# First maxima ahead of the gate's scores in the last stage, and a mask added by TensorE in self-attention

## The edit

It has two parts. In the last stage, TensorE's products for the queries and keys of item 1 and the first maxima of step 1 move ahead of the gate's scores; ScalarE keeps the queries of item 1 one place earlier, and VectorE keeps the keys of item 1 between the maxima of step 0 and those of step 1. In self-attention, TensorE adds -1e30 to the diagonal of each tile's scores with a second, accumulating product of the identity with a 128x128 diagonal matrix; VectorE no longer adds a mask and takes the maxima from PSUM, and ScalarE reads the exponentials' input from PSUM. The constant `no_self` shrinks from 512 to 128 columns. The list `RISES` of semaphore counts is the same but for the order of its entries.

```diff
@@ _CONSTS
-           ("no_self", HALF * T)]
+           ("no_self", P)]
@@ tensor, self_attention
                         b = t // HALF
-                        mm = pe.matmul(XY(it)[:, b, t % HALF * T:(t % HALF + 1) * T],
-                                       lhsT=s_qT[it][:, t * P:(t + 1) * P], rhs=s_kT[it][:, b * T:(b + 1) * T],
-                                       start=True, stop=True)
+                        k = t % HALF
+                        pe.matmul(XY(it)[:, b, k * T:(k + 1) * T], lhsT=s_qT[it][:, t * P:(t + 1) * P],
+                                  rhs=s_kT[it][:, b * T:(b + 1) * T], start=True, stop=False)
+                        mm = pe.matmul(XY(it)[:, b, k * T + k * P:k * T + (k + 1) * P], lhsT=ident, rhs=K("no_self"),
+                                       start=False, stop=True)
                     mm.then_inc(*S["s_scores"].up(now))
@@ tensor, heads_and_experts
                 first_maxima(now, 0)
+                pe.wait_ge(*S["q_kept"].at(now, ITEMS + 1))
+                queries(now, 1, 1)
+                pe.wait_ge(*S["m_k_kept"].at(now, 1))
+                keys(now, 1, 2)
+                first_maxima(now, 1)
                 pe.wait_ge(*S["xT_kept"].at(now, 5 * ITEMS + 4))
                 for it in items:
...
                 mm.then_inc(*S["logits"].up(now))
-                first_maxima(now, 1)
-                pe.wait_ge(*S["q_kept"].at(now, ITEMS + 1))
-                queries(now, 1, 1)
-                pe.wait_ge(*S["m_k_kept"].at(now, 1))
-                keys(now, 1, 2)
                 first_maxima(now, 2)
@@ scalar, self_attention
-                        e = act.activation(s_S[it][:, t], s_S[it][:, t], ACT.Exp, bias=s_mx[it][:, t:t + 1],
+                        scores = XY(it)[:, t // HALF, t % HALF * T:(t % HALF + 1) * T]
+                        e = act.activation(s_S[it][:, t], scores, ACT.Exp, bias=s_mx[it][:, t:t + 1],
                                            accum_out=s_sum[it][:, t:t + 1])
@@ scalar, heads_and_experts
+                keep_queries(now, 1, 1)
                 quad_of(now, 0, 1)
-                keep_queries(now, 1, 1)
                 keep_queries(now, 2, 3)
@@ vector, self_attention
-                    v.tensor_tensor(s_S[it].rearrange("p (b t) n -> p b (t n)", b=IB), XY(it), over(K("no_self"), 1, IB),
-                                    ALU.add).then_inc(*own.next())
-                    v.wait_ge(*own.all())
-                    v.tensor_reduce(s_mx[it], s_S[it], AX.X, ALU.max, negate=True).then_inc(*S["s_max"].up(now))
+                    v.tensor_reduce(s_mx[it].rearrange("p (b t) -> p b t", b=IB),
+                                    XY(it).rearrange("p b (t n) -> p b t n", n=T), AX.X, ALU.max, negate=True
+                                    ).then_inc(*S["s_max"].up(now))
@@ vector, heads_and_experts
                 maxima(now, 0)
                 maxima(now, 1)
+                keep_keys(now, 1, 2)
                 maxima(now, 2)
                 maxima(now, 3)
-                keep_keys(now, 1, 2)
                 ranks(now, 1, 0, 0, ITEMS, PS[:, 0:1, 0:ITEMS * TILES * EXPERTS], K("m_bg"), m_wide)
@@ host constants
-        "no_self": own.reshape(P, -1),
+        "no_self": -1e30 * np.eye(P, dtype=np.float32),
```

More of the change, by code:

```diff
@@ L99 @@
     4, "g_accT": 4, "g_out_sq": 4, "g_onT": 4, "rms_made": 13, "g_combined": 1, "s_q": 4, "s_scores": 4,
-    "s_exp": 4, "turned": 5, "s_PT_kept": 4, "l_made": 4, "m_QK": 16, "m_max_scores": 64, "m_max_read": 64,
-    "m_k_kept": 4, "m_v_made": 4, "m_mxT": 16, "m_v_kept": 4, "m_q_less": 16, "m_scores": 128, "w_made": 2,
+    "s_exp": 4, "turned": 5, "s_PT_kept": 4, "l_made": 4, "m_QK": 16, "m_max_scores": 64, "m_k_kept": 4,
+    "m_max_read": 64, "m_v_made": 4, "m_mxT": 16, "m_v_kept": 4, "m_q_less": 16, "m_scores": 128, "w_made": 2,
     "m_wT_kept": 1, "m_bias": 4, "m_exp": 128, "m_pv": 32, "m_moe_sum": 128, "m_acc": 4, "m_moe": 32,
@@ L2259 @@
     earlier = (p <= n).astype(np.float32)
-    own = np.zeros((P, HALF, T), np.float32)
-    for h in range(HALF):
-        own[np.arange(P), h, h * P + np.arange(P)] = -np.finfo(np.float32).max
     k = {
```

## The computation

```python
q = jnp.einsum('blh,oh->blo', x, Wq) + bq
k = jnp.einsum('blh,oh->blo', x, Wk) + bk
v = jnp.einsum('blh,oh->blo', x, Wv) + bv
attn = jnp.einsum('blh,bmh->blm', q / hidden, k)
attn = jnp.where(eye[None, :, :], -jnp.finfo(attn.dtype).max, attn)
attn = jax.nn.softmax(attn, axis=-1)
return jnp.einsum('blm,bmh->blh', attn, v)
```

```python
attn = jnp.einsum('bqhd,bkhd->bhqk', q, k) / jnp.sqrt(jnp.asarray(hd, x.dtype))
attn = jax.nn.softmax(attn, axis=-1)
attn_out = jnp.einsum('bhqk,bkhd->bqhd', attn, v).reshape(B, S, D)
gate = jax.nn.softmax(x @ W_gate + b_gate, axis=-1)
top_g, top_i = jax.lax.top_k(gate, TOP_K)
combine = jnp.sum(jax.nn.one_hot(top_i, E, dtype=x.dtype) * top_g[..., None], axis=2)
expert_out = jnp.einsum('bsd,edf->bsef', x, W_experts) + b_experts
moe_out = jnp.einsum('bsef,bse->bsf', expert_out, combine)
return attn_out + moe_out
```

## The kernel as it stood

| | |
|---|---|
| time, median of 3 | 1634.47 us (1633.54 to 1635.11) |
| the profiled execution | 1635.28 us, span 1633.2 us |
| busy: TensorE, VectorE, ScalarE | 84%, 76%, 57% of the span |
| chain that ended last | TensorE 63%, VectorE 30%, ScalarE 3% |
| granted TensorE clock, mean | 0.922 |
| first part of the last stage, first round, 605 to 642 us | TensorE 27.19, VectorE 21.80, ScalarE 14.68 us busy; granted clock 0.78 |
| scores to outputs of self-attention, first round, 508 to 533 us | TensorE 22.28, VectorE 13.26, ScalarE 15.71 us busy; granted clock 0.93 |
| load of the constants | 1320 KB in one transfer, 13.3 us from issue to landing; 4.59 us of its queue's issuing are in the chain at the start |

### One profiled run, no edit

How to read it: one execution, slowest core, us unless ns; L and a number is a source line. 1 busy time by engine, 2 the same in 40 slices (tenths; PEclk the granted TensorE clock), 3 DMA queues, 4 the chain that set the end, 5 groups by cost and what they waited for, 6 DMA issues and landing times.

```text
span 1633.2 us, 30173 instructions
## 1 busy us (share of the span) xinstructions
PE 1368.2 (84%) x11984; PEld 967.1 (59%) x11984; DVE 1240.1 (76%) x2497; ACT 926.0 (57%) x1831; POOL 328.8 (20%) x277
## 2 busy tenths in 40 slices
PE   4487899999988777998964969999999779789886
PEld 2446677777766454544444557777777565445443
DVE  0776799999885765777667679999998766667776
ACT  3544577777755354554463627777776455356543
POOL 0030453232331210000000314442424212100000
PEclk9797999999998797999986969999999888889998
DMA  9900111111100000000000001110100000000000
GB/s 300 278 26 1 39 56 37 37 40 30 31 21 1 10 1 0 2 2 1 1 26 1 1 7 52 43 46 28 46 26 25 17 1 1 1 1 2 1 1 27
DMA packets 79066, 51.84 MB, mean 32 GB/s; under 512 B 5968, under 2 KB 76521, under 8 KB 78672
## 3 DMA queue, kind: packets, MB, share of 16 engines
q1 hardware_dynamic: 74832, 41.82, 8.6%
q0 software_dynamic: 4096, 8.11, 1.8%
HBM read 19.20 MB, written 31.00 MB: 31 GB/s over the span
## 4 chain that ended last, share of the span: by engine, by line
PE 63%; DVE 30%; ACT 3%; issue 2%; SPq 1%; DMA 0%; DVEq 0%; ACTq 0%
PE PS L1073 8%; PE PS L804 8%; DVE arena L1857 5%; DVE xs L2001 4%; PE PS L1115 4%; PE PS L763 3%; PE PS L747 3%; PE PS L791 3%; DVE xs L1548 2%; PE PS L498 2%; DVE stats L1530 2%; PE PS L812 2%; PE PS L843 2%; DVE arena L1660 2%; DVE arena L1658 2%
## 5 line engine op out<-in xcount | busy, mean ns | idle before, releaser
L1469 ACT ACTIVATE arena<-PS 128x512 f32<-128x512 f32 x256 | 138.6, 594 | 150.1 <-PE PS L1073 150.1
L2001 DVE TENSOR_REDUCE xs<-PS 128x4 f32<-128x1024 f32 x128 | 156.0, 1224 | 73.1 <-PE PS L1062 73.1
L1073 PE MATMUL PS<-arena 32*128 32x256 f32 x1024 | 146.2, 403 | 27.4 <-DVE xs L2001 25.6
L1062 PE MATMUL PS<-arena 32*128 32x256 f32 x1024 | 143.7, 421 | 13.1 <-DVE xs L2001 10.2
L2168 POOL TENSOR_SCALAR arena<-arena 128x512 f32<-128x512 f32 x56 | 83.2, 1486 | 321.3 <-ACT arena L1332 321.3
L1073 PEld LDWEIGHTS PS<-arena 32*128 32x128 f32 x1024 | 92.8, 186 | 87.9 <-issue 83.0
L804 PE MATMUL PS<-arena 128*128 128x128 f32 (+1 forms) x1024 | 127.9, 278 | 12.7 <-DVE arena L1857 12.7
L804 PEld LDWEIGHTS PS<-arena 128*128 128x128 f32 x1024 | 119.1, 191 | 24.8 <-DVE arena L1857 24.6
L1857 DVE TENSOR_TENSOR arena<-PS,consts 128x1024 f32<-128x1024 f32 x64 | 78.4, 1225 | 40.2 <-PE PS L791 40.2
L1336 ACT ACTIVATE arena<-arena 128x512 f32<-128x512 f32 x64 | 40.3, 630 | 110.1 <-POOL arena L2168 89.9
L1062 PEld LDWEIGHTS PS<-arena 32*128 32x128 f32 x1024 | 86.4, 195 | 17.9 <-issue 13.7
(11 more groups left out here) (268 smaller groups left out, 3569.0 us busy)
## 6 DMA issues: line engine op xcount, KB each, us to landing
sent<-zero SPq DMA_DIRECT2D x8, 1024.0 KB, 10.3
made<-zero SPq DMA_DIRECT2D x8, 1024.0 KB, 10.4
made<-arena SPq DMA_DIRECT2D x60, 128.0 KB, 1.8
arena<-sent SPq DMA_DIRECT2D x52, 128.0 KB, 2.1
weights<-w_pack SPq DMA_DIRECT2D x1, 3592.0 KB, 11.5
x_in<-x SPq DMA_DIRECT2D x8, 256.0 KB, 6.2
out<-xs SPq DMA_DIRECT2D x8, 256.0 KB, 2.4
consts<-const_pack SPq DMA_DIRECT2D x1, 1320.0 KB, 13.3
```

The source lines that it names most:

```text
L1062: mm = pe.matmul(max_banks(2 * m + part)[:, h % 2, t * T:(t + 1) * T], lhsT=m_Q[j][lanes, q, at:at + P], rhs=m_K[j][lanes, q, b * T:(b + 1 ...
L1073: mm = pe.matmul(PS[:, h, k * T:(k + 1) * T], lhsT=m_K[j][lanes, q, at:at + P], rhs=m_Q[j][lanes, q, b * T:(b + 1) * T], start=True, stop= ...
L1469: act.activation(m_P[i % 2][:, 4 * (g % 2) + h].rearrange("p k t -> p (k t)"), PS[:, h, :], ACT.Exp, scale=float(SD) ** -0.5).then_inc(*S[ ...
L2001: v.tensor_reduce(mx.rearrange("p t h -> p h t"), max_banks(s).rearrange("p h (t k) -> p h t k", k=T), AX.X, ALU.max, negate=True).then_in ...
```

## A guess before measuring

VectorE's queue, through what TensorE hands it, was taken to set the pace in the last stage's first part. Gains of 4.6, 0 and 0.3 us sum to 4.9, less 0.4: 1630.0 us, range 1627.3 to 1632.6.

## Measured

Run time went down by 1.0%.

With the change the kernel took 1617.3 us (1617.2 to 1619.86, 4 executions), against 1634.79 us before, measured beside it. The ratio is 0.9895, with a 95% interval of 0.9878 to 0.9912: 17.5 us faster, where 4.5 were forecast. The range ended at 1627.3.

What follows compares the result with a forecast made beforehand.

Steps and rivals of the forecast that it cites:

- The removed wait: Last stage, first part: of VectorE's 5.2 us idle 2.8 stay, so the ranks begin 2.3 us sooner in each round.
- the step from there to the end: Last stage, behind the ranks: all moves up by the 2.3 us gained in each of two rounds, 4.6 us.
- less 0.4 for clock and waits further on: Behind the edits: 0.4 us taken off the summed gain of 4.9 us.
- Self-attention by itself: Self-attention: VectorE loses 4.9 us of additions a round, TensorE becomes the limit, last maxima at 525.7 against 525.4; counted 0.
- The constant: Load at the start: constants shrink by 196 of 1320 KB, 2 us alone, estimated 0.3 us beside larger transfers.

## Looking back

### Why the prediction was wrong

The main cause of the measured gain is that TensorE spent less of the last stage at its low clock. The two traces are 17.8 us apart, and 15.2 of them lie between the first maxima of the last stage and step 3 of its heads, 7.0 in the first round and 8.2 in the second. They divide like this:

| piece of the last stage | round 1, us | round 2, us |
|---|---|---|
| VectorE no longer waits behind the gate's products, these at 4.79 us as before | 2.2 | 2.2 |
| the gate's products themselves, 3.74 and 4.16 us instead of 4.79 | 1.0 | 0.6 |
| from the start of the ranks to step 0 of the heads | 0.7 | 2.3 |
| from step 0 to step 3 | 3.1 | 3.1 |

The last three rows are the same instructions at a higher clock, 10.8 us in sum. In the largest, the stretch from step 0 to step 2 had a mean granted clock of 0.68 before and 1.00 after, and 10.07 us of TensorE's busy time against 7.21. The first row is the removed wait, but not clean of the clock either: step 1's scores took 2.09 us before and 1.15 after.

Point by point:

- **The removed wait was about right.** It was forecast that the ranks begin 2.3 us a round sooner, and counted from the first maxima they began 3.2 and 2.8 us sooner; at the old duration of the gate's products it would have been 2.2. That it came so close is in part luck: the forecast took the gate's products at 4.79 us, as before, and step 1's scores at the fast 1.15 us, where they had taken 2.09. In the two traces with extra products and the old order in which the gate's products took 3.74 us in one round, as after the change, the ranks began 8.98 us after the first maxima, against 7.36 with the new order, which is 1.6 us.
- **What failed is the step from there to the end,** that all behind the ranks moves up by the same time, "less 0.4 for clock and waits further on". It took the low clock of the kernel before as a constant, and let the clock enter in this stage only as a loss. But the profile before had granted 0.78 in this part of the stage and low stretches in the first steps behind it, on TensorE's path, so a shorter idle time could also give clock back. With four extra products a round on TensorE while it waits for the ranks, and nothing removed, the kernel before went to 0.9948 of its time; with two extra products a round just ahead of step 0, to 0.9958. With 5 us of VectorE work added to the changed kernel, its ratio went from 0.9895 to 0.9968, 12 us. The first two show the mechanism without the reordering, and the third the way back.
- **Self-attention by itself was right:** no gain was counted, and from the first score to the first scaled output it took 16.8 us instead of 17.0. The masks made TensorE the limit there, and the last maxima came 0.4 us later, as against 0.3 forecast. What the masks do further on isn't settled. The kernel with the reordering alone measured 0.9927 (1626.0 us), the one with the masks and the smaller constant alone 0.9976 (1634.7 us), both against a kernel before of which half the executions took 1634.5 us and half 1639.7. Against the lower half that is 8.5 us and nothing, while both parts together gained 17.5 us. Whether the rest comes from the masks by way of the clock, or from where the low stretches happen to fall, no run shows.
- **The constant** landed 13.2 us after its issue instead of 13.3. TensorE's first product began 0.34 us sooner (20.70 against 21.04), near the 0.3 estimated; in the three traces with the smaller constant it began at 20.61 to 20.70 us, in the four with the larger one at 21.04 to 21.28. The load shrank from 1320 to 1128 KB, by 192 and not 196.

What stays open: 2.6 us of the 17.8 lie outside this stretch, 0.6 before its first round and 2.0 between the rounds, and no run isolates them. Nor is it shown why the clock of the first steps stays low in one round and not in the other with the reordering alone (0.68 and 1.00). Where the low stretches fall also shifts with changes that don't touch the place: with the masks alone the same part of the last stage took 1.9 us more in one round and 1.3 less in the other, and with the four extra products the first maxima of the first round came 2.5 us later than before, ahead of any added work. So the pieces of one pair of traces are good to some 2 us, and the conclusion rests on the times of the kernels. The gain of the whole change was the same in three of its four executions (1617.2 to 1617.3 us) and 2.6 us smaller in the fourth.

### What to carry to other kernels

This rests on one kernel. Where a page shows a granted clock well below 1 in a stretch that sets the end, idle time of TensorE has a second price: the work behind it can run at little over half the rate (the scores behind the wait for the ranks took 2.09 us, and 1.15 with the wait filled). Work taken out of a wait, or harmless products put into it, can then gain more than the wait itself. So look at the granted clock in the stage behind the edit and give that term a size of its own (here 2.9 us a round for the first two steps of the heads), on both sides of the forecast.

### What was not expected of the hardware

- Products whose results nobody reads made the kernel faster: four of 128x512 (3.60 us of TensorE time, in each of the two rounds) brought 8 us by the medians, and 5.6 us against the lower group of the kernel before.
- Filling an idle stretch of only 2.3 us just ahead of the steps raised the clock there from 0.68 to 1.00 in both rounds, though the longer one of 5.09 us a little earlier was left as it was. In the second round all up to step 0 took as long as in the kernel before (29.51 and 29.50 us), and only the stretch behind differed (7.77 and 10.64 us).
- The gate's products (32 records of 8 columns each) took 3.74 us at a granted clock of 1.00, and 4.79 us where the mean was 0.76, which is 1.28 times as long. So narrow products, of which each has its own weight load, slow down with the clock as well.
- An exponential of 128x256 took 0.47 us from PSUM and 0.49 us from SBUF, and reading out its sum 0.20 and 0.19 us, so reading the scores where TensorE left them cost ScalarE nothing.
